# A graph attention layer on one core: mask matmuls of two slots back to back, then the dense work of both

## The chip, the cores and the metric

The kernel runs on one core of one Trainium2 chip. The metric is the device time of one execution in microseconds (us), lower is better. The kernel before takes 1712.52 us, the median of three runs (1712.17 to 1715.07).

## The reference

N = 8192 nodes with 512 features each, a dense adjacency matrix of 8192 x 8192 integers (0 or 1, about 2 in 1000 set), attention with 64 features, and a feed-forward part with 1024 hidden units.

```python
h = layernorm(x, ln1_g, ln1_b)
Wh = h @ W
e = (Wh @ a[:64, 0])[:, None] + (Wh @ a[64:, 0])[None, :]
e = where(e >= 0, e, 0.2 * e)
att = softmax(where(adj > 0, e, -9e15), axis=1)
x = x + (att @ Wh) @ fc_w.T + fc_b
h2 = layernorm(x, ln2_g, ln2_b)
m = gelu(h2 @ fc1_w.T + fc1_b)
return x + m @ fc2_w.T + fc2_b
```

## The kernel before

The softmax is taken apart: exp(leaky(s_i + d_j)) is a product of a factor of the row i and one of the column j, with one pair of factors where s_i + d_j is positive and another where it is negative. So attention becomes two sums over j with 0/1 masks: "edges" (adjacency) and "signs" (adjacency and sign). The masks are bytes that are read as fp8 weights of TensorE, and what is streamed past them (`uv`) is a table of Wh times the column factors, in three bf16 parts.

The rows are worked off in 16 **blocks** of 512 rows (`n`, NB = 16). A block has 16 **slots** (`j`), and in every slot each engine does its share, in the order in which the code was written; there is no scheduler. Engines meet only through semaphores.

TensorE (PE) in slot `j` of block `n` does:

- `attend(n, j)` (lines 763 and 765): 32 mask matmuls with fp8 weights and 195 bf16 columns, into `acc`. It waits for the masks of its slot (`mask_step`).
- `chain(n - 1, j)`: in nine of the 16 slots one step of the finished block n-1: turn the attention rows (`turn_h`, j = 3), project them (`fc`, lines 786 and 787, j = 4, 5, 11, 12), turn the normalised rows (`turn_h2`, line 796, j = 6, 7, 13, 14). All of them write the second half of `turn`, so each waits until the one before has been read by ScalarE and VectorE.
- `fc1` (lines 807 to 809): 12 float32 matmuls of 256 columns for one of eight hidden chunks, into the first half of `turn`. It waits for `gelu_done` of the chunk before, because all chunks share that half.
- `fc2` (lines 818 to 820): six matmuls of 512 columns into `rowp`, for the hidden chunk of the slot before. It waits for `m_ready` of that chunk. The first chunk of a half also waits for `out_added`: `rowp` still holds the sum of the half before.

This text calls chain, fc1 and fc2 of a slot its **dense work**, and the move from mask matmuls to dense work and back a **passage**. In a block of 512 rows the dense work is done in two halves of 256 rows; slots 0 to 7 do fc1 of the second half of block n-2, slots 8 to 15 that of the first half of block n-1. In slot 0 the dense work comes before attend, so a block has 15 passages: the dense work of slots 15 and 0 is in one piece, and so are the mask matmuls of slots 0 and 1.

ScalarE (ACT) in slot j: two gelu activations of the fc1 of slot j-1 (lines 611, 612), a copy for the chain in five slots, two or three of the four sign tables of slot j+3 (line 580), and the conversion of one 1 MB piece of the adjacency matrix to bytes (line 570). It issues half of the loads of these pieces too, and SyncE (SP) the other half.

VectorE (DVE) in slot j: its own sign tables of slot j+3 (`own_signs`, line 1029), `low_m` (line 1146, the low part of the gelu of slot j-1, which gives `m_ready`), turning of byte pieces (line 1019), the two mask operations of slot j+2 (lines 1043, 1045), and in single slots steps of the chain (`add_attention`, line 1126, with `x1_done`; `normalise2`, `low_h2`) and `add_out` (line 1115: x plus `rowp`, gives `out_added`). These are the first lines of VectorE's slot, as far as they run in slot 9:

```python
if j == 9 and halves > 1:
    add_out(n - 2, 1)
if not (last and j >= 13 or n == 0 and j < 1):
    own_signs(n + (j + 3) // 16, (j + 3) % 16)
...
if j:
    low_m_of(j - 1)
```

`add_out(n - 2, 1)` waits for the last fc2 of its half, which TensorE does in slot 8; `low_m_of(8)` gives the `m_ready` of the first fc2 of the next half, which TensorE does in slot 9.

Of the kernel before, what the change touches and what calls it, by code (L numbers as in the profile page):

```python
# [64 lines left out]
def gat_layer(nc, x, adj, W, a, fc_wT, fc_b, ln1_g, ln1_b, ln2_g, ln2_b, fc1_wT, fc1_b, fc2_wT, fc2_b, out):  # L65
# [36 lines left out]
    with ExitStack() as ctx:  # L102
# [582 lines left out]
        def _(pe):  # L685
# [67 lines left out]
            def attend(n, b):  # L753

                pe.wait_ge(mask_step, 32 * n + (2 * b + 2))
                if n == 0:
                    pe.wait_ge(uv_rest, 6 * (b // 4) + 6)
                for s in range(SUB):
                    if b == 0 and not (n == 0):
                        pe.wait_ge(evac_step, EV * n + (s + 1 - EV))  # L760
                    for k in range(4):
                        c = 4 * b + k
                        pe.matmul(acc[:, s, 0:PART], eb[:, (b // 4) % 2, b % 4, P * s:P * s + P, k], uv[:, c, 0:PART],  # L763
                                  start=(c == 0), stop=(c == NT - 1), skip_group_check=True)
                        mm = pe.matmul(acc[:, s, PART:2 * PART], sbm[:, b % CR, P * s:P * s + P, k],  # L765
                                       uv[:, c, PART:2 * PART], start=False, stop=(c == NT - 1), skip_group_check=True)
                mm.then_inc(masks_used, 1)

            def turn_h(m, to=turn[:, 1, :]):
                pe.wait_ge(evac_step, EV * m + EV)  # L770
                if not (m == 0):
                    pe.wait_ge(h2l_ready, 4 * m)
                for s in range(SUB):
                    mm = pe.transpose(to[:, P * s:P * s + P], hcat[:, s, :].bitcast(F32), ident[:])
                mm.then_inc(h_turned, 1)

            def fc(m, p, t, to=turn[:, 1, :]):

                if p == 0 and t == 0:
                    pe.wait_ge(hT_ready, m + 1)  # L780
                if p == 1 and t == 0:
                    pe.wait_ge(h2l_ready, 4 * m + 2)
                if t:
                    pe.wait_ge(x1_done, 4 * m + (2 * p + 1))
                rows = hT[:, P * (2 * p + t):P * (2 * p + t) + P]
                pe.matmul(to, rows, fch[:], start=True, stop=False)  # L786
                pe.matmul(to, rows, fcl[:], start=False, stop=True).then_inc(fc_done, 1)  # L787

            def turn_h2(m, p, t, to=turn[:, 1, :]):
                pe.wait_ge(xhat2_ready, 4 * m + (2 * p + t + 1))  # L790
                if t == 0:
                    pe.wait_ge(x1_done, 4 * m + (2 * p + 2))
                else:
                    pe.wait_ge(h2l_ready, 4 * m + (2 * p + 1))
                for c in range(KC):
                    mm = pe.transpose(to[:, P * c:P * c + P], xhat[:, t, P * c:P * c + P], ident[:])  # L796
                mm.then_inc(h2_turned, 1)

            def fc1(m, p, h, to=turn[:, 0, :], free=0):

                if h == 0:
                    pe.wait_ge(h2l_ready, 4 * m + (2 * p + 2))
                if not (m == 0 and p == 0 and h == 0):
                    pe.wait_ge(gelu_done, 16 * m + (8 * p + h - free))
                for c in range(KC):
                    w, wl = w1h[:, c, P * h:P * h + P], w1l[:, c, P * h:P * h + P]
                    pe.matmul(to[:, 0:256], w, h2h[:, p, c, :], start=(c == 0), stop=False)  # L807
                    pe.matmul(to[:, 0:256], w, h2l[:, p, c, :], start=False, stop=False)  # L808
                    mm = pe.matmul(to[:, 0:256], wl, h2h[:, p, c, :], start=False, stop=(c == KC - 1))  # L809
                mm.then_inc(fc1_done, 1)  # L810

            def fc2(m, p, h):
                pe.wait_ge(m_ready, 16 * m + (8 * p + h + 1))
                if h == 0 and not (m == 0 and p == 0):
                    pe.wait_ge(out_added, 2 * m + p)
                for t in range(2):
                    hi, lo = m_h[:, h % 2, P * t:P * t + P], m_l[:, h % 2, P * t:P * t + P]
                    pe.matmul(rowp[:, t, :], hi, w2h[:, h, :], start=(h == 0), stop=False)  # L818
                    pe.matmul(rowp[:, t, :], hi, w2l[:, h, :], start=False, stop=False)  # L819
                    mm = pe.matmul(rowp[:, t, :], lo, w2h[:, h, :], start=False, stop=(h == HC - 1))  # L820
                if h == HC - 1:
                    mm.then_inc(fc2_done, 1)

            def chain(m, j):

                if j == 3:
                    turn_h(m)
                if j in (4, 5):
                    fc(m, 0, j - 4)
                if j in (6, 7):  # L830
                    turn_h2(m, 0, j - 6)
                if j in (11, 12):
                    fc(m, 1, j - 11)
                if j in (13, 14):
                    turn_h2(m, 1, j - 13)

            def slot(n, j, halves=2):

                if j:
                    attend(n, j)  # L840
                if halves:
                    chain(n - 1, j)
                if j < 8 and halves > 1:
                    fc1(n - 2, 1, j)
                if j >= 8:
                    fc1(n - 1, 0, j - 8)
                if j == 0 and halves > 1:
                    fc2(n - 2, 0, 7)
                if 1 <= j < 9 and halves > 1:
                    fc2(n - 2, 1, j - 1)  # L850
                if j >= 9:
                    fc2(n - 1, 0, j - 9)
                if j == 0:
                    attend(n, j)

            def fc1_bias(j):

                pe.wait_ge(w_landed[j % 4], 16 * (j // 4 + 1))
                for i in range(4):
                    h = 4 * (j % 2) + i  # L860
                    mm = pe.matmul(rowp[:, 0, h:h + 1], xrows[:, j % 4, P * i:P * i + P], lnc[:, 3, j // 2:j // 2 + 1],
                                   start=(j == 0 and i == 0), stop=(j >= 6), skip_group_check=True)
                mm.then_inc(c1_done, 1)
# [8 lines left out]
            for j in range(16):  # L872
                if j == 8:
                    pe.wait_ge(w_low, 8)
                if j == 9:
                    pe.wait_ge(c1_ready, 1)
                    pe.wait_ge(w_low, 16)
                slot(1, j, halves=1)
            for n in range(2, NB):
                for j in range(16):  # L880
                    slot(n, j)

            m = NB - 1
            for j in range(8):
# [451 lines left out]
```

## Time and profile before

| | |
|---|---|
| median of three runs | 1712.52 us (1712.17 to 1715.07) |
| the profiled execution | 1711.63 us, its span 1709.9 us |
| mean granted TensorE clock | 0.988 of full speed |
| PE busy | 1629.9 us (95% of the span) |
| PE weight loads (PEld) busy | 1501.4 us (88%) |
| DVE busy | 1257.5 us (74%) |
| ACT busy | 1188.2 us (69%) |
| bytes moved | 330.49 MB, mean 193 GB/s |

The span is the time from the first to the last instruction on the core; the execution's own time is 1.7 us longer. Busy shares are means over the whole span: the first 305 us make the tables and the first two blocks, then 14 blocks run alike to about 1617 us, and what follows is the dense work that is left. PE's ends are modelled, so the starts of matmuls are the better measure: what a matmul costs in a stream is the distance to the next start, not its duration.

### The profile page before, as it was taken

The page shows a single profiled execution, that of the slowest core. Times are in us where ns is not written, and L with a number is a line of the kernel's source. Part 1 is how long each engine was busy: PE and PEld are TensorE (multiplying, and loading weights), DVE is VectorE, ACT ScalarE, POOL GpSimd, SP SyncE. Part 2 cuts the span into 40 slices and gives each one's busy share as a digit, 9 for nine tenths or more (in the row PEclk, how much of TensorE's full clock was granted, in tenths as well). Part 3 has the DMA queues.
Part 4 walks back from the last instruction along what each step waited for, and adds up shares of the span by engine and source line. Part 5 has one row for each costly group of instructions (what it writes and reads, how often), then busy time and mean ns, then how long its engine had stood idle before and what let it go on. Part 6 is the DMA issues. An engine that isn't in the chain of part 4 may idle for free.

```text
span 1709.9 us, 34432 instructions
## 1 busy us (share of the span) xinstructions
PE 1629.9 (95%) x14113; PEld 1501.4 (88%) x14113; DVE 1257.5 (74%) x2383; ACT 1188.2 (69%) x1514; POOL 70.1 (4%) x169
## 2 busy tenths in 40 slices
PE   5997669999999999999999999999999999999988
PEld 5986668999999999999999999999999999999977
DVE  4579887777787777777777877777777778777642
ACT  1567887777777777777776777777777767777322
POOL 1110000000000000000000000000000000000000
PEclk9998989999999999999999999999999999999999
DMA  7985999889889889888888898988888888888010
GB/s 180 238 229 139 249 246 223 205 199 212 207 192 214 201 207 206 206 205 206 199 211 208 191 214 203 205 208 207 206 203 201 210 211 189 215 201 198 26 38 25
DMA packets 176749, 330.49 MB, mean 193 GB/s; under 512 B 22416, under 2 KB 22608, under 8 KB 174544
## 3 DMA queue, kind: packets, MB, share of 16 engines
q1 hardware_dynamic: 101232, 185.13, 44.3%
q10 hardware_dynamic: 75360, 143.17, 36.9%
q8 instruction: 111, 1.82, 0.5%
q14 instruction: 46, 0.38, 0.1%
HBM read 311.41 MB, written 16.81 MB: 192 GB/s over the span
## 4 chain that ended last, share of the span: by engine, by line
PE 88%; DMA 5%; DVE 3%; ACT 3%; issue 1%; ACTq 0%; SPq 0%; POOL 0%; DVEq 0%
PE acc L763 19%; PE acc L765 19%; PE turn L807 7%; PE turn L809 7%; PE turn L808 7%; PE rowp L820 7%; PE rowp L819 7%; PE rowp L818 7%; DMA adj_ring<-in_adj 4%; PE rowp L709 3%; PE turn L690 2%; PE turn L796 1%; ACT byte_ring L570 1%; PE turn L786 1%; DMA lnc<-in_ln_b 1%; PE turn L787 1%
## 5 line engine op out<-in xcount | busy, mean ns | idle before, releaser
L763 PE MATMUL acc<-uv,edges 128*128 128x195 bf16 x4096 | 739.1, 250 | 27.3 <-DVE edges L1045 17.5
L765 PE MATMUL acc<-uv,signs 128*128 128x195 bf16 x4096 | 736.9, 250 | 0.0
L570 ACT ACTIVATE byte_ring<-adj_ring 128x2048 int8<-128x2048 int32 x250 | 474.6, 1898 | 44.6 <-DMA adj_ring<-in_adj 22.9
L763 PEld LDWEIGHTS acc<-uv,edges 128*128 128x128 fp8e4 x4096 | 406.5, 99 | 91.5 <-issue 65.3
L580 ACT ACTIVATE signs<-srows,sd_tab 128x512 int8<-128x512 f32 x549 | 433.3, 868 | 20.6 <-PE acc L765 20.6
L765 PEld LDWEIGHTS acc<-uv,signs 128*128 128x128 fp8e4 x4096 | 405.0, 99 | 0.8
L611 ACT ACTIVATE m_f<-turn,c 128x256 f32<-128x256 f32 x256 | 121.1, 473 | 363.9 <-PE turn L809 363.8
L807 PE MATMUL turn<-h,w1h 128*128 128x256 f32 x1024 | 302.6, 295 | 3.5 <-DVE h L1141 3.5
L809 PE MATMUL turn<-h,w1l 128*128 128x256 f32 x1024 | 289.1, 282 | 0.0
L808 PE MATMUL turn<-h,w1h 128*128 128x256 f32 x1024 | 289.0, 282 | 0.0
L1146 DVE TENSOR_TENSOR m_l<-m_f,m_h 128x256 fp32r<-128x256 f32 x256 | 107.6, 421 | 182.6 <-ACT m_h L612 182.6
L1029 DVE TENSOR_SCALAR signs<-srows,nd_tab 128x512 uint8<-128x512 f32 x467 | 216.2, 514 | 23.6 <-PE acc L765 23.6
L820 PE MATMUL rowp<-w2h,m_l 128*128 128x512 f32 x512 | 202.4, 395 | 0.0
L818 PE MATMUL rowp<-w2h,m_h 128*128 128x512 f32 x512 | 201.2, 393 | 1.2 <-DVE m_l L1146 1.1
L807 PEld LDWEIGHTS turn<-h,w1h 128*128 128x128 f32 x1024 | 194.7, 190 | 8.1 <-DVE h L1141 4.2
L819 PE MATMUL rowp<-w2l,m_h 128*128 128x512 f32 x512 | 201.8, 394 | 0.0
L808 PEld LDWEIGHTS turn<-h,w1h 128*128 128x128 f32 x1024 | 195.2, 191 | 4.1
L809 PEld LDWEIGHTS turn<-h,w1l 128*128 128x128 f32 x1024 | 194.8, 190 | 0.0
L1045 DVE SCALAR_TENSOR_TENSOR edges<-edges,signs 128x512 uint32<-128x512 uint32 x256 | 177.0, 692 | 8.8
L1019 DVE STREAM_TRANSPOSE edges<-byte_ring 128x512 uint32<-128x512 uint32 x256 | 172.5, 691 | 12.4 <-ACT byte_ring L570 12.2
L1043 DVE SCALAR_TENSOR_TENSOR signs<-edges,signs 128x512 uint32<-128x512 uint32 x256 | 171.3, 669 | 2.2
L1141 DVE TENSOR_TENSOR h<-turn,h 128x512 fp32r<-128x512 f32 x60 | 41.5, 691 | 109.0 <-ACT h L605 109.0
(121 smaller groups left out, 1484.0 us busy)
## 6 DMA issues: line engine op xcount, KB each, us to landing
adj_ring<-in_adj SPq DMA_DIRECT2D x500, 256.0 KB, 4.2
adj_ring<-in_adj ACTq DMA_DIRECT2D x500, 256.0 KB, 5.3
xnext<-in_x SPq DMA_DIRECT2D x32, 512.0 KB, 7.1
out_rows<-xrows SPq DMA_DIRECT2D x32, 512.0 KB, 6.3
adj_ring<-in_x ACTq DMA_DIRECT2D x18, 256.0 KB, 7.9
srows<-f_src_rows SPq DMA_DIRECT2D x16, 256.0 KB, 6.3
xrows<-in_fc_wT SPq DMA_DIRECT2D x16, 256.0 KB, 7.1
adj_ring<-in_x SPq DMA_DIRECT2D x14, 256.0 KB, 8.0
```

The costliest lines, as they stand in the source:

```text
L570: act.activation(byte_ring[:, at, :].bitcast(I8), adj_ring[:, slot, :], ACT.Sign, scale=-1.0, bias=0.5)\
L580: last = act.activation(sbi[:, b % CR, :, k], srows[:, n % 2, :], ACT.Sign, bias=d_tab[:, 4 * b + k:4 * b + k + 1])
L763: pe.matmul(acc[:, s, 0:PART], eb[:, (b // 4) % 2, b % 4, P * s:P * s + P, k], uv[:, c, 0:PART], start=(c == 0), stop=(c == NT - 1), skip_ ...
L765: mm = pe.matmul(acc[:, s, PART:2 * PART], sbm[:, b % CR, P * s:P * s + P, k], uv[:, c, PART:2 * PART], start=False, stop=(c == NT - 1), s ...
L807: pe.matmul(to[:, 0:256], w, h2h[:, p, c, :], start=(c == 0), stop=False)
L808: pe.matmul(to[:, 0:256], w, h2l[:, p, c, :], start=False, stop=False)
L809: mm = pe.matmul(to[:, 0:256], wl, h2h[:, p, c, :], start=False, stop=(c == KC - 1))
L818: pe.matmul(rowp[:, t, :], hi, w2h[:, h, :], start=(h == 0), stop=False)
L819: pe.matmul(rowp[:, t, :], hi, w2l[:, h, :], start=False, stop=False)
L820: mm = pe.matmul(rowp[:, t, :], lo, w2h[:, h, :], start=False, stop=(h == HC - 1))
L1029: last = dve.tensor_scalar(sbu[:, b % CR, :, k], srows[:, n % 2, :], nd_tab[:, 4 * b + k:4 * b + k + 1], float(EDGE_BYTE), ALU.is_lt, ALU. ...
L1045: dve.scalar_tensor_tensor(e, e, EDGE_WORD, sg, ALU.bitwise_and, ALU.bitwise_xor).then_inc(mask_step, 1)
```

## The change

From the third block on (`n` from 2 to 15) TensorE takes the slots 2 to 13 in pairs: the mask matmuls of slots j and j+1, then the dense work of j, then that of j+1. In the second of a pair the chain's step stands between fc1 and fc2 instead of ahead of fc1. Slots 0 and 1 stay as they were, and so do 14 and 15. A block then has nine passages (slots 0 and 1, six pairs, 14, 15 with the next 0) in place of 15. Nothing is added or removed on any engine, and the code of ScalarE, VectorE, GpSimd and SyncE is not touched.

```diff
-            def slot(n, j, halves=2):
-
-                if j:
-                    attend(n, j)
-                if halves:
+            def dense(n, j, halves=2, second=False):
+
+                if halves and not second:
                     chain(n - 1, j)
                 if j < 8 and halves > 1:
                     fc1(n - 2, 1, j)
                 if j >= 8:
                     fc1(n - 1, 0, j - 8)
+                if second:
+                    chain(n - 1, j)
                 if j == 0 and halves > 1:
                     fc2(n - 2, 0, 7)
                 if 1 <= j < 9 and halves > 1:
                     fc2(n - 2, 1, j - 1)
                 if j >= 9:
                     fc2(n - 1, 0, j - 9)
+
+            def slot(n, j, halves=2):
+
+                if j:
+                    attend(n, j)
+                dense(n, j, halves)
                 if j == 0:
                     attend(n, j)
 
+            def iteration(n):
+
+                dense(n, 0)
+                attend(n, 0)
+                attend(n, 1)
+                dense(n, 1)
+                for j in range(2, 14, 2):
+                    attend(n, j)
+                    attend(n, j + 1)
+                    dense(n, j)
+                    dense(n, j + 1, second=True)
+                for j in (14, 15):
+                    slot(n, j)
...
             for n in range(2, NB):
-                for j in range(16):
-                    slot(n, j)
+                iteration(n)
```

Two places show how the order moves. The first is PE behind the fc2 of slot 8, which is the last of its half (`rowp` is the sum of fc2, `acc` the attention sums). Before, the mask matmuls of slot 9 follow:

```order
L818 MATMUL rowp<-w2h,m_h 128x512
L819 MATMUL rowp<-w2l,m_h 128x512
L820 MATMUL rowp<-w2h,m_l 128x512
L763 MATMUL acc<-uv,edges 128x195 [waits mask_step]
L765 MATMUL acc<-uv,signs 128x195
```

In the changed kernel PE goes on with the fc1 of slot 9 (`turn` is its sum) at that place:

```order
L818 MATMUL rowp<-w2h,m_h 128x512
L819 MATMUL rowp<-w2l,m_h 128x512
L820 MATMUL rowp<-w2h,m_l 128x512
L807 MATMUL turn<-h,w1h 128x256 [waits gelu_done]
L808 MATMUL turn<-h,w1h 128x256
L809 MATMUL turn<-h,w1l 128x256
```

What moved: the 32 mask matmuls of slot 9 now stand ahead of the dense work of slot 8, so that 12 matmuls of fc1 are all that is left between this fc2 and the fc2 of slot 9. That one begins so, in both kernels:

```order
L807 MATMUL turn<-h,w1h 128x256
L808 MATMUL turn<-h,w1h 128x256
L809 MATMUL turn<-h,w1l 128x256
L818 MATMUL rowp<-w2h,m_h 128x512 [waits out_added,m_ready]
L819 MATMUL rowp<-w2l,m_h 128x512
```

Its waits are the same as before. The second place is VectorE's slot 9 in the kernel before (`xrows` takes the output rows, `m_l` is the low part of gelu):

```order
L1115 TENSOR_TENSOR xrows<-rowp,xrows 128x1024 [waits fc2_done,out_biased]
L1029 TENSOR_SCALAR signs<-srows,nd_tab 128x512 [waits masks_used]
L1029 TENSOR_SCALAR signs<-srows,nd_tab 128x512
L1146 TENSOR_TENSOR m_l<-m_f,m_h 128x256 [waits gelu_done]
L1019 STREAM_TRANSPOSE edges<-byte_ring 128x4x4x32 [waits bytes_ready]
```

Nothing moved here: in the changed kernel the same five rows stand in the same order, with line numbers that are 19 higher.

## Rows read from the trace of the kernel before

**Rows 1.** The page's part 4, the chain that ended last, shares by engine.

```profile
PE 88%; DMA 5%; DVE 3%; ACT 3%; issue 1%; ACTq 0%; SPq 0%; POOL 0%; DVEq 0%
```

**Rows 2.** Groups by line, PE, 300 to 1615 us: count, busy, mean ns, idle before.

```profile
L763 PE MATMUL acc<-uv,edges 128*128 128x195 bf16 x3584 | 638.4, 248 | 0.0
```

**Rows 3.** Stretches: two single slots, slots 15 to 1, one block (last: clock, DMA, GB/s).

```profile
730.89:736.51 5.62, 5.62 (x51) 5.17 (x51) 3.50 (x6) 4.71 (x7) 0.00 (x0) 1.00 0.70 148
736.51:742.14 5.63, 5.63 (x52) 5.18 (x51) 5.33 (x10) 4.07 (x6) 0.00 (x0) 1.00 1.03 231
...
772.03:788.88 16.85, 16.85 (x152) 15.70 (x151) 15.49 (x32) 14.14 (x19) 0.00 (x0) 1.00 0.81 176
678.06:772.03 93.97, 93.97 (x830) 86.62 (x829) 71.86 (x133) 70.00 (x89) 2.95 (x8) 1.00 0.90 205
```

**Rows 4.** Waits, 231 to 1620 us: us in total, times, longest.

```profile
PEld acc L763 <- issue: 60.3, 216, 0.3
DVE xrows L1115 <- PE rowp L820: 30.7, 14, 2.2
```

**Rows 5.** Timeline of PE, end of slot 8 and begin of slot 9: start us, us.

```profile
736.27 0.40 PE L820 MATMUL rowp<-w2h,m_l 128*128 128x512 f32 x1
736.51 0.26 PE L763 MATMUL acc<-uv,edges 128*128 128x195 bf16 x1
```

**Rows 6.** Timeline of VectorE in its slot 9: start us, us, idle before.

```profile
736.78 1.22 DVE L1115 TENSOR_TENSOR xrows<-rowp,xrows 128x1024 f32<-128x1024 f32 x1 [2.20 <-PE rowp L820]
737.92 0.91 DVE L1029 TENSOR_SCALAR signs<-srows,nd_tab 128x512 uint8<-128x512 f32 x2
738.71 0.42 DVE L1146 TENSOR_TENSOR m_l<-m_f,m_h 128x256 fp32r<-128x256 f32 x1
```

**Rows 7.** Timeline of PE, dense work of slots 15 and 0 in one piece.

```profile
776.26 0.39 PE L818 MATMUL rowp<-w2h,m_h 128*128 128x512 f32 x1
...
777.42 0.40 PE L820 MATMUL rowp<-w2h,m_l 128*128 128x512 f32 x1
777.65 0.28 PE L807 MATMUL turn<-h,w1h 128*128 128x256 f32 x1
...
778.96 0.28 PE L809 MATMUL turn<-h,w1l 128*128 128x256 f32 x1
779.08 0.39 PE L818 MATMUL rowp<-w2h,m_h 128*128 128x512 f32 x1
```

**Rows 8.** Chain that ended last, 1600 to 1710 us: start us, us, what.

```profile
1628.45 0.34 DVE m_l L1146
```

**Rows 9.** Timeline of PE at that place, where fc2 waits for `m_l`.

```profile
1627.48 0.28 PE L809 MATMUL turn<-h,w1l 128*128 128x256 f32 x1
1628.84 0.50 PE L818 MATMUL rowp<-w2h,m_h 128*128 128x512 f32 x1 [1.08 <-DVE m_l L1146]
1629.17 0.39 PE L819 MATMUL rowp<-w2l,m_h 128*128 128x512 f32 x1
```

**Rows 10.** Timeline of ScalarE: gelu of slot 9's and of slot 15's fc1.

```profile
740.94 0.47 ACT L611 ACTIVATE m_f<-turn,c 128x256 f32<-128x256 f32 x1 [1.56 <-PE turn L809]
...
776.46 0.47 ACT L611 ACTIVATE m_f<-turn,c 128x256 f32<-128x256 f32 x1 [1.09 <-PE turn L809]
```

**Rows 11.** Timeline of PE, the fc2 of slot 4.

```profile
711.28 0.39 PE L818 MATMUL rowp<-w2h,m_h 128*128 128x512 f32 x1
```

**Rows 12.** Timeline of VectorE, `add_attention` right behind it.

```profile
712.70 0.68 DVE L1126 TENSOR_TENSOR xrows<-turn,xnext 128x512 f32<-128x512 f32 x1
```

**Rows 13.** Stretches around two waits of PE, columns as in rows 3.

```profile
261.00:264.00 3.00, 0.41 (x3) 0.41 (x4) 1.16 (x2) 3.00 (x4) 0.00 (x0) 1.00 1.03 268
264.00:267.00 3.00, 3.00 (x19) 2.81 (x19) 2.83 (x6) 2.24 (x3) 0.00 (x0) 0.54 1.05 226
...
1627.00:1630.00 3.00, 1.92 (x12) 1.55 (x11) 3.00 (x5) 0.84 (x2) 0.00 (x0) 1.00 0.21 80
```

## Prediction

> **What bounds the kernel now.** I began with the chain that ended last: TensorE (PE) holds 88% of it [rows 1], so the question is whether PE ever waits. Grouped by line between 300 and 1615 us, the mask matmuls have no idle time before them [rows 2], and no other line of PE has any there either. These are the 14 blocks that the change touches, and PE runs through them without one wait. The stretches say the same: a block takes 93.97 us, in all of which PE is busy, while VectorE needs 71.86 and ScalarE 70.00 us of it [rows 3]. So work on PE that goes away is time gained, and any wait that PE gets is time lost in full: there is no idle time in which it could hide. Two questions follow: what does a passage cost PE, and does the new order make PE wait?
>
> **What a passage costs.** Nothing is added or removed; six passages of a block go (15 to nine), in 14 blocks: 84. The trace has a piece of each block in which a passage is already missing: from the mask matmuls of slot 15 to the end of the dense work of slot 1, three slots share two passages. It takes 16.85 us [rows 3]. Three single slots without a chain step take 3 x 5.62 = 16.86 or 3 x 5.63 = 16.89 us [rows 3]. So one passage costs 0.01 to 0.04 us; I take 0.03. The starts agree: the mask matmuls begin 0.24 us after the last start of fc2 (736.27 to 736.51 [rows 5]), where fc1 behind fc2 begins after 0.23 (777.42 to 777.65 [rows 7]).
>
> 84 x 0.03 = **2.5 us gained**.
>
> One row says otherwise. The first weight load of the mask matmuls shows 60.3 us of idle time on the weight path in 216 passages [rows 4], 0.28 us each, put down to nothing but issue. Were that lost time, 84 passages would give back 23.5 us. But the last matmul of fc2 is still streaming in that time: its successor begins 0.24 us later, no later than a further fc2 matmul would. I keep 0.28 as the far bound.
>
> The Trainium skill (TensorE: Matmul & The Clock Gate, section "Architectural detail: the array is 16x 32x32, not 1x 128x128") says that PE's queue can pull weight loads ahead of matmuls in flight. By that a passage would cost nothing, and the gain would be 0 in place of 2.5 us. The row of idle time shows that the load is not pulled ahead at a passage; the starts show that it hardly matters.
>
> **What the new order makes PE wait for.** I went through every wait in the dense work of a pair, because what used to have 32 mask matmuls (2.7 us) between producer and consumer now has only an fc2 or an fc1.
>
> *fc1 of the second slot* waits for the gelu of the first, and only an fc2 lies between. The dense work of slots 15 and 0 does just this in each block: fc2 starts at 776.26, gelu at 776.46 [rows 10], and the next fc1 at 777.65 [rows 7], 0.23 us behind the last start of fc2, the distance of an unhindered stream. It needs ScalarE to be free when fc1 ends. In slot 9 ScalarE was idle for 1.56 us by then [rows 10], and over the block a quarter of its time is free. Cost nil; if it is late, every microsecond counts.
>
> *The chain's step of the second slot* waits for VectorE's answer to the first. For `fc` in slot 5 that is `add_attention`: fc2 starts at 711.28 [rows 11], `add_attention` at 712.70 for 0.68 us [rows 12], so it is done 2.1 us after that start. In the new order six fc2 and twelve fc1 matmuls pass first, 779.08 - 776.26 = 2.82 us [rows 7]. It fits with 0.7 us to spare, thanks to the chain's step standing behind fc1. The turns of slots 7 and 13 wait for the same sort of answer. Cost nil; what such an answer is late beyond 0.7 us would be lost in each of these three places of a block. PE issues no loads, so none moves with the change, except as far as ScalarE, which issues half of them, is held up or let go.
>
> *fc2 of slot 9* is the exception. It is the first of its half and needs `out_added` and the `m_ready` of slot 8, and VectorE makes them one after the other: it cannot begin `add_out` before the last fc2 of slot 8. From the start of that last matmul (736.27 [rows 5]) it takes 0.51 us to `add_out` (736.78), which with its hand-over holds VectorE until 737.92; then come the two sign tables, and `low_m` starts at 738.71 [rows 6], 2.44 us after that matmul. In the tail PE starts 0.39 us after `low_m` does (1628.45 [rows 8], 1628.84 [rows 9]). So fc2 of slot 9 can start 2.83 us after the last fc2 matmul of slot 8. Before, the mask matmuls covered that. Now only fc1 lies between: 779.08 - 777.42 = 1.66 us [rows 7]. PE waits 2.83 - 1.66 = 1.17 us. A restarted fc2 also takes 0.33 us to its second matmul (1628.84 to 1629.17 [rows 9]) in place of 0.23, so 0.10 more. VectorE itself is not late: it sat idle before `add_out` in 14 blocks, 30.7 us together [rows 4], and PE's earlier mask matmuls free its sign tables sooner.
>
> 14 x 1.27 = **17.8 us lost**. Queued behind that wait on PE are the mask matmuls of slots 10 and 11; VectorE makes their masks meanwhile, and every engine behind PE merely gains time.
>
> **Sum.** -2.5 + 17.8 = +15.3 us. Against the profiled execution's 1711.6 that is 1726.9; the median of the runs lies 0.9 higher, so I predict 1727.5 us, 0.9% slower. A measurement can tell about 0.2%, 3.4 us, from no change.
>
> **Rivals.**
>
> 1. *ScalarE is late in the pairs.* Its two shares of a pair now come in one bunch behind PE's, a piece of the adjacency may land late for its conversion, and then gelu is late for fc1 of the second slot. For it: the spare time there is small, 777.65 less the two gelu activations from 776.46 on leaves some 0.3 us. Against: 1.1 to 1.6 us of idle time ahead of gelu [rows 10]. If each of the 84 pairs lost 0.1 to 0.2 us, 8 to 17 us come on top: 1736 to 1744.
> 2. *A passage is dear.* If the 0.28 us of [rows 4] are real time on PE, 84 x 0.28 = 23.5 us come back against 17.8 lost: 1712.5 - 5.7 = 1706.8, faster. It decides from 17.8 / 84 = 0.21 us per passage on. Against it stands the 16.85 us of [rows 3], which would have to be 16.6.
> 3. *In between*, passages of about 0.2 us cancel the wait: no change, 1712.5.
> 4. *A passage is free*, its weight load hidden altogether: 1712.5 + 17.8 = 1730.3. The Trainium skill's sentence on weight loads above would have it so.
> 5. *The wait costs the clock.* Behind a stretch in which PE was busy for 0.41 us of 3.00 the granted clock was 0.54, close to the lower level of 1.2 GHz (0.50); around the 1.36 us between starts in the tail it stayed at 1.00, which is 2.4 GHz [rows 13]. A wait of 1.2 us resembles the second. If it went as in the first, 3 us at half speed after each wait would cost 14 x 1.5 = 21 us on top of the forecast: 1748. The Trainium skill (TensorE: Matmul & The Clock Gate, section "A second HAM failure mode: psum-queue depth-cycling") warns that short idle gaps between groups of matmuls can bring the clock down.
>
> That the change does not do what it says is out: the order shows the pairs.
>
> **How the numbers follow.** Forecast 0.67, late ScalarE 0.14, dear passage 0.05, in between 0.04, free passage 0.08, clock 0.02. Slower by over 0.2% are the first, the second and the last two: 0.91; the same 0.04, faster 0.05. The range: the low end takes the wait at 1.12 us (`low_m` ends 0.34 after its start [rows 8], no restart) and a passage at 0.10, between the measured run and the far bound: 14 x 1.12 - 84 x 0.10 = +7.3, 1719.8, rounded out to 1719. The high end takes the wait at 1.35 us (PE waits for the whole 0.42 us of `low_m` [rows 6] and 0.05 more, as it did behind the 0.34 us in the tail [rows 8, 9]), a passage at 0.02, and 0.1 us lost in each pair: 18.9 - 1.7 + 8.4 = +25.6, 1738.
>
> **What the profile after would show.** A wait of PE for `low_m` (or for `add_out`), 14 times, about 1.2 us each, before the fc2 matmuls and nowhere else; blocks of some 95.1 us in place of 93.97, the piece from slot 15 to slot 1 still 16.85; two slots without chain steps in 11.20 to 11.25 us; ScalarE's idle time before gelu uneven, long before the first of a pair. I am wrong if PE also waits for gelu, if no wait appears at slot 9, or if pairs other than 8 and 9 save more than 0.1 us.

## The result and the profile after

The changed kernel takes 1730.06 us (median of six runs, 1725.39 to 1733.38) against 1712.86 us for the kernel before beside it: ratio 1.0094, 95% interval 1.0073 to 1.0114. It is 17.2 us slower; 1727.5 was predicted, with 1719 to 1738 as the range. The profiled execution took 1731.45 us, its span is 1729.7 us.

The first view is again the chain that ended last, shares by engine. PE has lost three points of it, VectorE (DVE) and the DMA have gained one each [rows 1]. A share of the whole span is too coarse for a change of 1%; the views that follow carry the reading.

```profile
PE 85%; DMA 6%; DVE 4%; ACT 3%; issue 1%; SPq 0%; ACTq 0%; POOL 0%; DVEq 0%
```

Who makes PE wait is told by the waits of PE alone, from 300 to 1635 us (us in total, times, longest). Before, this view had no row at all for PE. Now it has one:

```profile
PE rowp L818 <- DVE m_l L1165: 15.1, 14, 1.1
```

L818 is the first matmul of fc2, L1165 is `low_m` (L1146 before; lines behind the diff are 19 higher). One wait in each of 14 blocks, and no other. The groups by line from 320 to 1635 us say the same from the other side; idle time stands behind the second bar [rows 2]:

```profile
L763 PE MATMUL acc<-uv,edges 128*128 128x195 bf16 x3536 | 622.8, 248 | 0.0
...
L818 PE MATMUL rowp<-w2h,m_h 128*128 128x512 f32 x442 | 178.7, 404 | 15.1 <-DVE m_l L1165 15.1
```

How much a block lost is read from stretches (length, then busy time of PE, PEld, DVE, ACT, POOL; granted clock, DMA share, GB/s). The first is a whole block, the second the piece from slot 15 to slot 1 [rows 3], the third all 14 blocks, from VectorE's first reduction at the end of block 1 (`sum_parts`, which sums up `acc` behind the last mask matmuls of a block) to that at the end of block 15. The last line is the same stretch in the kernel before:

```profile
781.13:876.29 95.16, 94.08 (x829) 87.66 (x828) 71.16 (x133) 69.44 (x89) 2.96 (x8) 1.00 0.83 203
876.29:893.14 16.85, 16.85 (x151) 15.70 (x150) 15.48 (x32) 14.14 (x19) 0.00 (x0) 1.00 0.91 200
...
308.30:1640.56 1332.26, 1317.14 (x11594) 1227.26 (x11594) 988.76 (x1848) 958.08 (x1221) 43.10 (x112) 1.00 0.80 197
...
305.19:1620.71 1315.52, 1315.52 (x11594) 1212.46 (x11594) 998.77 (x1848) 965.62 (x1221) 42.98 (x112) 1.00 0.85 199
```

A block went from 93.97 to 95.16 us, and 1332.26 - 1315.52 is 16.7 us: nearly all of the 17.2. The piece that the change leaves alone is 16.85 us as before.

The place itself is slots 8 and 9, PE first (start us, us): the end of fc2 of slot 8, fc1 of slot 9, fc2 of slot 9.

```profile
842.03 0.40 PE L820 MATMUL rowp<-w2h,m_l 128*128 128x512 f32 x1
842.26 0.28 PE L807 MATMUL turn<-h,w1h 128*128 128x256 f32 x1
...
843.57 0.28 PE L809 MATMUL turn<-h,w1l 128*128 128x256 f32 x1
844.93 0.50 PE L818 MATMUL rowp<-w2h,m_h 128*128 128x512 f32 x1 [1.08 <-DVE m_l L1165]
845.27 0.40 PE L819 MATMUL rowp<-w2l,m_h 128*128 128x512 f32 x1
```

And VectorE at the same time:

```profile
842.53 1.23 DVE L1134 TENSOR_TENSOR xrows<-rowp,xrows 128x1024 f32<-128x1024 f32 x1 [3.76 <-PE rowp L820]
843.67 0.90 DVE L1048 TENSOR_SCALAR signs<-srows,nd_tab 128x512 uint8<-128x512 f32 x2
844.47 0.41 DVE L1165 TENSOR_TENSOR m_l<-m_f,m_h 128x256 fp32r<-128x256 f32 x1
```

VectorE does what it did before [rows 6], in the same 2.44 us from the last fc2 matmul to `low_m` (842.03 to 844.47). It had been idle for 3.76 us before `add_out`, where it was 2.20 before: it is not slower, it is asked later and PE comes back sooner.

### The profile page after: what moved, and what is told of

The parts are those of the page before. It is cut to its first block, busy times and chain, and to the rows that moved or that the text cites. A ratio compares the mean times of both kernels' runs of the same rounds, so it can differ in the third digit from the quotient of the medians.

```text
span 1729.7 us, 34432 instructions
## 1 busy us (share of the span) xinstructions
PE 1640.6 (95%) x14113; PEld 1524.1 (88%) x14113; DVE 1248.0 (72%) x2383; ACT 1180.9 (68%) x1514; POOL 69.6 (4%) x169
## 4 chain that ended last, share of the span: by engine, by line
PE 85%; DMA 6%; DVE 4%; ACT 3%; issue 1%; SPq 0%; ACTq 0%; POOL 0%; DVEq 0%
PE acc L765 19%; PE acc L763 19%; PE rowp L818 7%; PE turn L807 7%; PE rowp L820 7%; PE turn L809 7%; PE rowp L819 7%; PE turn L808 7%; DMA adj_ring<-in_adj 4%; PE rowp L709 2%; PE turn L796 1%; ACT byte_ring L570 1%; PE turn L690 1%; DMA lnc<-in_ln_b 1%; PE turn L786 1%
## 5 line engine op out<-in xcount | busy, mean ns | idle before, releaser
L1165 DVE TENSOR_TENSOR m_l<-m_f,m_h 128x256 fp32r<-128x256 f32 x256 | 107.2, 419 | 248.0 <-ACT m_h L612 248.0
L818 PE MATMUL rowp<-w2h,m_h 128*128 128x512 f32 x512 | 206.5, 403 | 16.3 <-DVE m_l L1165 16.2
L818 PEld LDWEIGHTS rowp<-w2h,m_h 128*128 128x128 f32 x512 | 96.9, 189 | 32.5 <-DVE m_l L1165 19.7
```

## The experiments

Time by the whole run is a blunt tool here. Where a kernel has eight runs or more, they spread over 10 to 15 us, and the profiles, one of each kernel, show a place where times differ that much: the first reduction at the end of block 1 came between 303.3 and 316.0 us, though no kernel here changes what runs before block 2, while from the first reduction of the last block to the last matmul it took 83.8 us in 11 of the 12 profiles and 83.4 in the other. So each kernel is judged by its **block**: the stretch from that first reduction to the one of block 15, by 14. The kernel before stands at 93.97 us, the change at 95.16.

| kernel | block, us | median, us | ratio to the runs of before beside it (95% interval) |
|---|---|---|---|
| the change | 95.16 | 1730.06 | 1.0094 (1.0073 to 1.0114) |
| slots 8 and 9 single | 93.84 | 1710.65 | 0.9988 (0.9970 to 1.0007) |
| pairs shifted | 94.07 | 1716.91 | 1.0018 (1.0003 to 1.0033) |
| `low_m` first | 94.10 | 1716.55 | 1.0016 (1.0000 to 1.0032) |
| signs last | 94.37 | 1717.94 | 1.0034 (1.0017 to 1.0050) |
| twice the passages | 94.70 | 1723.40 | 1.0049 (1.0018 to 1.0080) |
| fc1 behind fc1 | 101.00 | 1812.57 | 1.0578 (1.0547 to 1.0609) |
| chain ahead | 97.90 | 1766.42 | 1.0309 (1.0279 to 1.0339) |
| shifted, last pair undone | 94.23 | 1717.74 | 1.0024 (1.0001 to 1.0046) |
| fc2 deferred | 94.20 | 1716.11 | 1.0017 (0.9996 to 1.0038) |
| fc2 deferred, `add_out` late | 93.80 | 1710.86 | 0.9987 (0.9968 to 1.0006) |

My theory: the change gains six passages of about 0.03 us and loses one wait, in slot 9. Its rivals: every pair loses a little (ScalarE or the masks late), or a passage has another price.

### Slots 8 and 9 single again

```diff
-                for j in range(2, 14, 2):
+                for j in (2, 4, 6, 10, 12):
                     attend(n, j)
                     attend(n, j + 1)
                     dense(n, j)
                     dense(n, j + 1, second=True)
+                    if j == 6:
+                        slot(n, 8)
+                        slot(n, 9)
```

> Slots 8 and 9 go back to single slots, the other five pairs stay. One wait in slot 9 (VectorE's add_out, sign tables and low_m between the last fc2 of one half and the first of the next): the wait goes, five of six passages stay saved at 0.03 us, so 1712.9 - 14 x 5 x 0.03 = 1710.8 us, blocks of 93.8 us, no wait of PE between 300 and 1615 us. If instead every pair costs its share (ScalarE or the masks late, a sixth of the 17.2 us each): 1712.9 + 14.3 = 1727 us.

Measured: 1710.65 us, a block of 93.84 us, and no row for PE in the waits from 310 to 1610 us. The 14 blocks as one stretch:

```profile
315.96:1629.70 1313.74, 1313.74 (x11594) 1224.21 (x11594) 989.71 (x1848) 958.74 (x1221) 42.99 (x112) 1.00 0.80 200
```

One pair carried the whole loss; the five that stay gain (1315.52 - 1313.74) / 14 = 0.127 us in a block, 0.025 per passage. The rival that spreads the loss over the pairs falls.

### Which of VectorE's steps PE waits for

Two kernels change nothing on PE. In the first VectorE does `low_m` ahead of `add_out` in slot 9, in the second between `add_out` and the sign tables (there the two lines under `early` are swapped).

```diff
-                if j == 9 and halves > 1:
-                    add_out(n - 2, 1)
+                early = j == 9 and halves > 1
+                if early:
+                    low_m_of(8)
+                    add_out(n - 2, 1)
                 if not (last and j >= 13 or n == 0 and j < 1):
                     own_signs(n + (j + 3) // 16, (j + 3) % 16)
...
-                if j:
+                if j and not early:
                     low_m_of(j - 1)
```

> The changed kernel, but in slot 9 VectorE does low_m ahead of add_out and of the sign tables. Then m_ready is early and only out_added is left: add_out ends about 1.73 us after the start of the last fc2 matmul of slot 8, PE wants to go on 1.66 us after it. Wait of PE 0.1 us plus 0.1 for the restart, 14 times: 1712.9 - 2.4 + 2.8 = 1713.3 us. If ScalarE's gelu were what PE waits for, nothing changes: 1730 us.

> The changed kernel, but in slot 9 VectorE does low_m between add_out and the sign tables. The wait loses the 0.79 us of the sign tables: 1.24 - 0.79 = 0.45 us plus 0.13 for the restart, 14 times: 1712.9 - 2.4 + 8.1 = 1718.6 us. If ScalarE's gelu were what PE waits for, or if add_out alone set the wait, 1730 us or 1713 us.

Measured with the sign tables last: a block of 94.37 us, 0.80 less than the change. The waits of PE, 320 to 1600 us:

```profile
PE rowp L818 <- DVE m_l L1165: 4.1, 14, 0.3
```

1.1 us at the longest became 0.3: the wait shrank by the 0.79 us of the two sign tables, and the time of the run with it (1717.94 against 1718.6 expected). With `low_m` first the block is 94.10 us, and this is PE's timeline at the place:

```profile
1122.90 0.28 PE L809 MATMUL turn<-h,w1l 128*128 128x256 f32 x1
1123.23 0.47 PE L818 MATMUL rowp<-w2h,m_h 128*128 128x512 f32 x1
1123.54 0.39 PE L819 MATMUL rowp<-w2l,m_h 128*128 128x512 f32 x1
```

0.33 us between starts where an unhindered stream has 0.12: 0.21 us are left, where I had expected 0.1. This is the wait for `add_out` alone: in VectorE's timeline `low_m` starts at 1121.27 and is long done, and `add_out` starts at 1121.86 and takes 1.22 us. So PE waits for VectorE's queue and not for gelu, and the queue has three parts that can be taken apart: `add_out`, the sign tables, `low_m`.

### What a passage costs

The kernel before, with more passages: the mask matmuls of a slot in two halves, one ahead of chain and fc1 and one ahead of fc2.

```diff
                 if j:
-                    attend(n, j)
+                    attend(n, j, 0 if split else None)
                 if halves:
                     chain(n - 1, j)
...
                     fc1(n - 1, 0, j - 8)
+                if split:
+                    attend(n, j, 1)
```

> The kernel before, with the mask matmuls of slots 1 to 15 cut in two: half, chain and fc1, half, fc2. 15 more passages in each of 14 blocks and nothing else. A passage of 0.028 us: blocks of 93.97 + 0.42 = 94.39 us, about 6 us more in all, 1719. A passage of 0.28 us (the idle time of the weight path): 93.97 + 4.2 = 98.2 us, about 59 us more, 1772.

Measured: 1723.40 us. The 14 blocks as one stretch:

```profile
307.99:1633.72 1325.73, 1325.73 (x11605) 1213.50 (x11605) 986.14 (x1848) 990.19 (x1223) 43.01 (x112) 1.00 0.84 198
```

1325.73 - 1315.52 = 10.2 us for 210 passages, 0.049 us each; without the first of the blocks, which took 96.02 us (why stays open), it is 94.593 - 93.966 = 0.63 us for 15 passages, 0.042 each. PE is busy all the time. A passage into or out of half a slot is a little dearer than I took it, but far from 0.28 us.

### What covers gelu, and the chain's step

Two kernels take away a cover that the change leaves in place. In the first, fc2 goes ahead of both fc1, so that nothing stands between the two:

```diff
-                    dense(n, j)
-                    dense(n, j + 1, second=True)
+                    chain(n - 1, j)
+                    ffn2(n, j)
+                    ffn1(n, j)
+                    ffn1(n, j + 1)
+                    chain(n - 1, j + 1)
+                    ffn2(n, j + 1)
```

(`ffn1` and `ffn2` are the fc1 and the fc2 of `dense`.)

> The changed kernel with the dense work of a pair in the order chain, fc2, fc1, fc1, chain, fc2: nothing stands between the two fc1, so gelu of the first is no longer covered. Last fc1 start to the end of both gelu activations 1.2 us, less the 0.12 us that pass anyway, plus 0.1 for the restart: 1.2 us in each pair, 7 us in a block (101 us), 100 us in all, about 1811. The wait of slot 9 goes, as fc1 of 8 and 9 and the gelu wait stand before it. If gelu were not waited for, or came back sooner than thought: blocks of 93.8 us, 1711.

Measured: 1812.57 us, a block of 101.00. PE waits for the second gelu activation, 320 to 1600 us:

```profile
PE turn L807 <- ACT m_h L612: 71.6, 77, 0.9
```

One wait per pair, and the wait of slot 9 is gone. The second kernel puts the chain's step ahead of fc1 in both slots of a pair:

```diff
-                    dense(n, j + 1, second=True)
+                    dense(n, j + 1)
```

> The changed kernel with the chain's step ahead of fc1 in the second slot of a pair too. VectorE's answer to the first step takes 2.1 to 2.3 us from the start of fc2, and only the 1.39 us of fc2 cover it: PE waits 0.8 us in slots 5 and 13, 1.0 us in slot 7, plus 0.1 each for the restart, 2.8 us in a block on top of the 1.36 of slot 9: blocks of 98 us, 39 us more than the change, about 1769. If the place of the chain's step did not matter: 95.2 us, 1730.

Measured: 1766.42 us, a block of 97.90. The waits of PE, 320 to 1600 us, in the order slot 9, 7, 13, 5:

```profile
PE rowp L818 <- DVE m_l L1165: 14.1, 13, 1.1
PE turn L796 <- DVE h L1160: 10.9, 13, 0.8
PE turn L796 <- DVE xrows L1145: 9.0, 13, 0.7
PE turn L786 <- DVE xrows L1145: 7.8, 13, 0.6
```

The three further waits cost 97.90 - 95.16 = 2.74 us in a block. That is what the flag `second` is worth in the three pairs of a block that need it, and what they would cost if each were simply two slots put together.

### Other pairs

The same nine passages with other pairs, so that the mask matmuls of 9 and 10 stand between the two fc2:

```diff
-                for j in range(2, 14, 2):
+                for j in (2, 4, 6, 9, 11, 13):
+                    if j == 9:
+                        slot(n, 8)
                     attend(n, j)
...
-                for j in (14, 15):
-                    slot(n, j)
+                slot(n, 15)
```

> Nine passages as in the change, but the pairs are 2-3, 4-5, 6-7, 9-10, 11-12, 13-14, with 8 and 15 single, so that two slots of mask matmuls (5.5 us) stand between the last fc2 of one half and the first of the next. One wait in slot 9: it is covered, all six passages stay saved, 1712.9 - 2.4 = 1710.5 us, blocks of 93.8 us. If pairs as such cost: 1730 us. If a passage is worth 0.28 us: 1712.9 - 23.5 = 1689 us.

A miss: 1716.91 us, slower than before by 0.2%. The wait of slot 9 is gone and most blocks of the profile take 93.79 us, but three of them 94.4 to 95.6, and there PE waits (320 to 1600 us):

```profile
PE turn L807 <- ACT m_h L612: 3.2, 3, 1.5
```

ScalarE's timeline at the first of these waits (the bracket holds the idle time before and what ended it):

```profile
391.90 0.48 ACT L611 ACTIVATE m_f<-turn,c 128x256 f32<-128x256 f32 x1 [2.67 <-PE turn L809]
391.91 0.80 ACTq L486 DMA_DIRECT2D adj_ring<-in_adj  x2
...
400.89 1.91 ACT L570 ACTIVATE byte_ring<-adj_ring 128x2048 int8<-128x2048 int32 x1 [1.72 <-DMA adj_ring<-in_adj]
402.70 0.46 ACT L611 ACTIVATE m_f<-turn,c 128x256 f32<-128x256 f32 x1
403.06 0.47 ACT L612 ACTIVATE m_h<-turn,c 128x256 fp32r<-128x256 f32 x1
```

and PE's, in slot 0:

```profile
403.67 0.36 PE L807 MATMUL turn<-h,w1h 128*128 128x256 f32 x1 [1.52 <-ACT m_h L612]
```

The loads that ScalarE issues stand in its queue behind its wait for fc1: its half of the piece that it converts at 400.89 went out at 391.91, though the place for it was free some 2.7 us earlier: SyncE's half of the same piece went out at 389.25. ScalarE comes out of the last pair with the work of two slots in hand, has no time left to make up for 1.72 us of waiting, and so the gelu of slot 15 comes late and the fc1 of slot 0 waits. But the late issue alone does not make the wait. ScalarE's half goes out 2.1 to 2.7 us after SyncE's at this place of 13 blocks; PE waits where its last load then takes 7.4 to 8.6 us to land (8.6 here, at 400.86), in three, and not where it takes 5.3 to 6.8 us, in ten. Why these three loads take longer stays open. This is my rival of a late ScalarE, at a place where the change does not put it. To test that, the last pair is undone:

```diff
-                for j in (2, 4, 6, 9, 11, 13):
+                for j in (2, 4, 6, 9, 11):
...
-                slot(n, 15)
+                for j in (13, 14, 15):
+                    slot(n, j)
```

> Pairs 2-3, 4-5, 6-7, 9-10, 11-12, and 8, 13, 14, 15 single: the shifted kernel without its last pair. There three single waits of fc1 in slot 0 for gelu of slot 15 (0.5 to 1.7 us) cost 0.29 us per block: ScalarE comes out of pair 13-14 with two slots of work in hand and only one slot of mask matmuls to do it in. If so, these waits go: blocks of 93.84 us, no wait of PE between 310 and 1610 us, about 1711. If shifting the pairs to odd slots as such brings them, they stay: 94.1 us.

The waits for gelu went, as expected, but the block is 94.23 us in place of 93.84, for another wait (320 to 1600 us):

```profile
PE turn L796 <- DVE xrows L1147: 3.4, 13, 0.3
```

The turn in slot 13 now follows the pair 11 and 12 too closely for `add_attention` on VectorE. The cause of the first wait is confirmed: at that place ScalarE's half of the piece now goes out within 0.5 us of SyncE's, and no conversion waits for it, though its last load takes 7.3 to 7.9 us to land in seven of 13 blocks. My number for the kernel was wrong.

### Two kernels that keep all nine passages

If only slot 9's fc2 is too early, it can go behind the mask matmuls of the next pair:

```diff
+                if j == 10 and halves > 1:
+                    fc2(n - 1, 0, 0)
                 if halves and not second:
                     chain(n - 1, j)
...
-                if j >= 9:
+                if j >= 9 and not (j == 9 and halves > 1):
                     fc2(n - 1, 0, j - 9)
```

> The changed kernel, but the fc2 of slot 9 goes behind the mask matmuls of slots 10 and 11, ahead of the dense work of slot 10: nine passages as in the change, and 5.5 us of mask matmuls between the last fc2 of one half and the first of the next. If the wait in slot 9 is all that the change lost, it is covered: blocks of 93.79 us, no wait of PE between 310 and 1610 us, 2.4 us less than before in all, ratio 0.9986. If what is moved only makes PE wait elsewhere (for gelu in slot 11, or for masks): blocks of 94.2 us or more.

1716.11 us, a block of 94.20: the wait moved. PE now comes to the mask matmuls of slot 11 before VectorE, still held up by `add_out`, has made their masks (320 to 1610 us):

```profile
PE acc L763 <- DVE edges L1066: 3.0, 14, 0.2
```

So I also put `add_out` behind the masks in VectorE's slot 9, since `out_added` is no longer urgent:

```diff
-                if j == 9 and halves > 1:
-                    add_out(n - 2, 1)
                 if not (last and j >= 13 or n == 0 and j < 1):
                     own_signs(n + (j + 3) // 16, (j + 3) % 16)
...
                     masks(n + (j + 2) // 16, (j + 2) % 16)
+                if j == 9 and halves > 1:
+                    add_out(n - 2, 1)
```

> As the kernel with the deferred fc2 (blocks of 94.20 us, PE waiting 0.2 us in each for the masks of slot 11), and in VectorE's slot 9 add_out goes behind the masks of slot 11. Sign tables, low_m, turning and masks then run 1.1 us sooner or earlier still, and out_added is needed only after the mask matmuls of slots 10 and 11. If add_out in front of VectorE's queue is what made PE wait in both kernels: no wait of PE between 320 and 1610 us, blocks of 93.79 us, 2.4 us less than before in all, ratio 0.9986. If VectorE is short of time in slots 9 and 10 altogether: a wait stays, 94.0 us or more.

1710.86 us, and the 14 blocks as one stretch, PE busy in all of it:

```profile
309.37:1622.55 1313.18, 1313.18 (x11594) 1228.38 (x11594) 989.50 (x1848) 958.16 (x1221) 43.25 (x112) 1.00 0.81 200
```

93.80 us in a block, 0.167 us under the kernel before, which is 0.028 us for each of six passages. This is the whole gain of the idea, 2.3 us in 14 blocks. The interval of the whole run, 0.9968 to 1.0006, can't tell it from no change; the blocks can, as far as one profile of each kernel goes: within either profile they agree to 0.01 us.

## Why the prediction was right

**What bounds the kernel.** Held. PE had no idle time to hide a wait in, and each wait of PE shows up in the length of its block: 1.19 us net in the change, 0.40 with the sign tables last, 2.74 more with the chain's steps ahead.

**A passage costs 0.03 us.** Held: 0.028 with all six saved, 0.025 with five. The row of 0.28 us of idle time on the weight path [rows 4] was no time on PE; the kernel with 15 more passages would have shown 59 us and showed 10. The prediction's reading by starts saw one side of a passage only, 0.01 us. On the other side, in the trace of the kernel before, the last mask matmul of slot 9 starts at 739.21, fc1 at 739.24 and its second matmul at 739.44: 0.23 us where 0.09 and 0.12 would be the two unhindered distances, 0.02 more. Together that is the 0.03 again. The Trainium skill (TensorE: Matmul & The Clock Gate, section "Architectural detail: the array is 16x 32x32, not 1x 128x128") says that PE's queue can pull weight loads ahead of matmuls in flight. A passage that is free by that is not what the runs show: 0.03 to 0.05 us is left, and the measurement decides.

**No wait for gelu, none for the chain's step.** Held in all 84 pairs. Both covers are real and thin: without the fc2 between two fc1 a block takes 101.00 us, with the chain's step ahead of fc1 97.90. The expectations had sized these at 101 and 98.

**The wait in slot 9.** Right in place, cause and number of times, a little small. From the last fc1 start to fc2 PE took 1.36 us (843.57 to 844.93) in place of 0.12, so the wait is 1.24 us, and I had 1.17; the restart cost 0.11 (844.93 to 845.27, less 0.23), and I had 0.10. The step that was mis-sized is the hand-over from `low_m` to PE. I took 0.39 us from its start, by a row of the tail's chain [rows 8], and it is 0.46 here (844.47 to 844.93), the 0.41 us of the instruction and 0.05 more. Times 14 that is 1 us. The tail had shown the same, in another view. The chain lists an instruction only from where the piece before it ends, here `add_out` at 1628.45; VectorE's timeline has the start itself, as the rows of slot 9 have [rows 6]:

```profile
1628.37 0.75 DVE L1146 TENSOR_TENSOR m_l<-m_f,m_h 128x256 fp32r<-128x256 f32 x2
```

From 1628.37 (the first of these two) to PE's 1628.84 is 0.47 us. The sum took one start from the timeline and the other from the chain.

**The sum.** +15.3 us predicted, +16.7 measured in the 14 blocks, +17.2 in the medians. In the blocks the loss is 14 x 1.36 = 19.0 (the wait of 1.24 us and what the restarted fc2 took longer, 0.12); what is left of it, 19.0 - 16.7 = 2.3, is the gain (predicted 2.5).

**The rivals.** A dear passage, and one of about 0.2 us, fall with the kernel of twice the passages. A late ScalarE did not occur in the change, but it is no straw man: the shifted pairs have it. The clock did not fall: in the rows of the stretches the granted clock of the blocks is 1.00, 2.4 GHz, with 14 waits of PE of 1.08 us in them, and it is 1.00 too with the 77 waits of 0.93 us of fc1 behind fc1. The Trainium skill (the same page, section "A second HAM failure mode: psum-queue depth-cycling") warns that short and frequent gaps between groups of matmuls bring the clock down. One or six gaps of this length in a block did not; more frequent ones no run here shows.

**What the profile after was to show.** One wait of PE, 14 times, before fc2 and nowhere else: yes. Blocks of about 95.1 us: 95.16. The piece from slot 15 to slot 1 at 16.85 us: yes. Two slots without chain steps in 11.20 to 11.25 us: the one such pair, 8 and 9, runs from 833.87 to 846.44, 12.57 us, and 11.21 without the 1.36 us that the wait and the restart cost. No other pair saves more than 0.1 us: the five others save 0.025 each on average. ScalarE idle long before the first gelu of a pair and not before the second: it is idle for 2.2 to 4.5 us before the first of each of the six pairs of one block and not at all before the second; these are slots 8 and 9.

```profile
841.07 0.47 ACT L611 ACTIVATE m_f<-turn,c 128x256 f32<-128x256 f32 x1 [2.19 <-PE turn L809]
...
845.04 0.47 ACT L611 ACTIVATE m_f<-turn,c 128x256 f32<-128x256 f32 x1
```

## What to carry to other kernels

Putting like work together on one engine shortens the way between producer and consumer for everything that was kept apart before. Go through each wait in the merged piece, write down what the other engine has queued ahead of the step that is waited for, and compare that with what is left as cover; a single place, here an `add_out` of 1.2 us and two sign tables ahead of a `low_m` of 0.4 us, can cost more than all the rest saves. And price the gain by a piece of the trace that already has the new order: 16.85 us for three slots with two passages said 0.03 us, where the row of idle weight loads suggested 0.28. And take the two ends of a distance from one view: the start of an instruction on the chain that ended last can be later than its start on the timeline, here by 0.08 us.

## What the runs showed of the hardware that I had not expected

The spread of the runs is not in the blocks. The kernel before took 1706.21 to 1720.80 us in 35 runs on one chip; the end of block 1 wanders by 13 us between the 12 profiles, while in nine of them the blocks agree to 0.04 us, and the tail agrees to 0.5 us between all. So the first 300 us or so are the likely source; there is one profile of each kernel, and none shows two runs of the same. For a change of 0.14% the length of a block in one profile tells more than the medians of a dozen whole runs.
